# Output pass of an mLSTM and MoE block: most tokens during the last nine expert blocks, the rest joined in expert order

**Trace summary.** The page is one execution under the profiler, slowest core; times in us unless marked ns, Lnnn a source line. Parts: engine busy times, 40 slices in busy tenths (PEclk is TensorE's granted clock), DMA queues, the critical chain, the costliest instruction groups (busy, mean ns, idle before and its releaser), DMA issues.

```text
span 219.2 us, 6057 instructions
## 1 busy us (share of the span) xinstructions
PE 209.7 (96%) x1812; PEld 170.1 (78%) x1822; DVE 162.1 (74%) x491; ACT 139.6 (64%) x326; POOL 93.3 (43%) x130
## 2 busy tenths in 40 slices
PE   7998998899999999999999999999999999997993
PEld 6887855364655555799999999999999999995431
DVE  5989588879687778567679866897779866953180
ACT  2388858899888788765566555755575465551053
POOL 5675970466677773003333343234333333435100
PEclk9999999999999999999999999999999999999999
DMA  6999999991394111410780220201111010000398
GB/s 169 311 392 412 394 177 203 212 203 60 117 327 170 63 52 65 118 36 16 228 279 15 61 59 24 59 25 54 60 34 47 22 30 25 18 24 14 119 352 295
DMA packets 23617, 29.26 MB, mean 133 GB/s; under 512 B 3319, under 2 KB 18687, under 8 KB 23585
## 3 DMA queue, kind: packets, MB, share of 16 engines
q1 hardware_dynamic: 18994, 20.42, 27.8%
q0 software_dynamic: 3424, 8.36, 15.9%
q10 hardware_dynamic: 1168, 0.10, 0.4%
HBM read 19.99 MB, written 9.34 MB: 134 GB/s over the span
## 4 chain that ended last, share of the span: by engine, by line
PE 83%; DVE 7%; issue 3%; DMA 3%; ACT 2%; POOL 1%; DVEq 0%; SPq 0%; POOLq 0%
PE bank L1222 16%; PE head_bank L1222 15%; PE bank L1231 15%; PE head_bank L1180 6%; PE bank L1192 6%; PE bank L1170 5%; PE bank L1052 4%; PE bank L1169 2%; PE bank L1208 2%; PE head_bank L1150 2%; DMA w_sb<-y_tokens 2%; PE head_bank L1296 2%; PE bank L1109 2%; PE head_bank L1078 1%; PE bank L1296 1%
## 5 line engine op out<-in xcount | busy, mean ns | idle before, releaser
L451 POOL DMA_INDIRECT y_tokens<-ffn,idx x39 | 39.1, 1004 | 79.8 <-DVE ffn L1011 78.9
L1231 PE MATMUL bank<-w_sb,dm 128*128 x312 | 41.3, 275 | 0.0
L445 POOL DMA_INDIRECT xs_sorted<-xn,pos x32 | 31.4, 982 | 21.9 <-DVE pos L855 9.3
L1222 PE MATMUL bank<-xsT,wc 128*128 128x128 f32 x320 | 39.1, 275 | 0.0
L1231 PEld LDWEIGHTS bank<-w_sb,dm 128*128 128x128 f32 x312 | 38.0, 192 | 0.2 <-issue 0.2
L1222 PEld LDWEIGHTS bank<-xsT,wc 128*128 128x128 f32 x320 | 37.3, 192 | 0.2 <-issue 0.2
L883 DVE TENSOR_TENSOR cm<-dm,head_bank 128x1024 f32<-128x1024 f32 (+1 forms) x32 | 29.1, 950 | 11.1 <-PE head_bank L1180 10.0
L1222 PE MATMUL head_bank<-xsT,wc 128*128 128x128 f32 x304 | 37.1, 275 | 0.0
L1222 PEld LDWEIGHTS head_bank<-xsT,wc 128*128 128x128 f32 x304 | 35.5, 192 | 0.0
L587 ACT ACTIVATE wc<-w_sb 128x512 f32 x39 | 24.6, 630 | 14.3 <-issue 14.2
L566 ACT ACTIVATE dm<-bank 128x512 f32<-128x512 f32 x48 | 26.9, 596 | 3.8 <-PE bank L1170 3.5
(11 more groups left out here) (192 smaller groups left out, 340.5 us busy)
## 6 DMA issues: line engine op xcount, KB each, us to landing
x_sb<-in_L_attn_x SPq DMA_DIRECT2D x16, 256.0 KB, 4.8
w_sb<-in_L_ffn_w SPq DMA_DIRECT2D x8, 512.0 KB, 8.7
w_sb<-negated_rows POOLq DMA_DIRECT2D x8, 508.0 KB
xs_sb<-xs_sorted SPq DMA_DIRECT2D x13, 192.0 KB, 2.5
xs_sorted<-b_sb SPq DMA_DIRECT2D x1, 2048.0 KB, 10.4
w_sb<-y_tokens SPq DMA_DIRECT2D x8, 256.0 KB, 4.3
out_x<-w_sb SPq DMA_DIRECT2D x8, 256.0 KB, 2.8
y_tokens<-ffn,idx POOLq DMA_INDIRECT x39, 2.3
```

The costliest lines, as they stand in the source:

```text
L445: pool.indirect_dma_start(xs_dram, bass.IndirectOffsetOnAxis(ap=pos[:, t:t + 1], axis=0), xn[:, t, :], None).then_inc(s_scat, 16)
L451: pool.indirect_dma_start(y_dram, bass.IndirectOffsetOnAxis(ap=idx[:, j:j + 1], axis=0), ys_sb[:, j // CH % 2, j % CH, :], None, bounds_ch ...
L1222: last = pe.matmul(bank[2 * (j % 2) + k][:, c * P:(c + 1) * P], wc[:, j % 3, m:m + P], xsT[:, j % 2, :], start=True, stop=True)
L1231: last = pe.matmul(bank[6 + j % 2][:, 0:D], uT[:, j % 2, c, :], w2_sb[:, bass.ds(e * (HC * D) + c * D, D)], start=(c == 0), stop=(c == HC ...
```

**Old kernel.**

| what | value |
|---|---|
| median time of 3 runs | 223.19 us (222.71 to 224.19) |
| profiled execution, its own time | 221.1 us |
| its span | 219.2 us |
| TensorE matmul (PE) busy | 209.7 us, 96% |
| VectorE (DVE) busy | 162.1 us, 74% |
| ScalarE (ACT) busy | 139.6 us, 64% |
| GpSimd (POOL) busy | 93.3 us, 43% |
| granted TensorE clock | 0.999 |

**Reference program.**

```python
xn = _layernorm(x)
s  = attention(xn)            # 4 heads, decay gates, then a layernorm per head times gamma
g  = _silu(moe(xn))           # top-1 of 8 experts, each w1 (128 to 2*512), gate, w2 (512 to 128)
return x + s * g              # x is (16, 256, 128): 4096 tokens of 128 float32
```

**Patch.** The last nine of the 39 blocks (`LATE`) are no longer scattered to `y_tokens`. The read-back, the product with s and the sum with x for all tokens run during blocks 33 to 37 and cover the first 30 blocks' tokens; the places of the other tokens hold zeros in `y_tokens`, so their output rows are first x alone. Of the eight sums with x, three run on GpSimd and five on VectorE; the identity matmuls and ScalarE copies at the end are gone. s is written to `xn`, and s and x are stored side by side in DRAM (`sx_dram`). For each late block, GpSimd gathers s and x in expert order, VectorE computes silu(y)*s + x (`join`), and GpSimd scatters the rows over the output after all eight stores have landed. The normalisation steps go four to a block instead of three, and from block 34 on the weight copy is ScalarE's alone.

```diff
+    LATE = 9
+    JL = NBLK - LATE
+    CL = JL // CH
+    SOLO = 34
+    PRODUCTS_AT = {33: (0, 1, 2), 34: (3, 4), 35: (5, 6), 36: (7,)}
+    ADDS_AT = {34: (1,), 35: (3,), 36: (5, 6), 37: (7,)}
+    POOL_ADDS = (0, 2, 4)
+    JOINS_AT = {37: (0, 1), 38: (2,), 39: (3, 4), 40: (5, 6, 7, 8)}
+    GATHERS_AT = {27: (0,), 28: (1,), 29: (2, 3, 4)}
...
+            sp.dma_start(y_dram.rearrange("(p n) d -> p (n d)", p=P).rearrange("p (m c) -> p m c", c=S),
+                         zeros[:, :].unsqueeze(1).to_broadcast([P, T * D // S, S])).then_inc(s_yz, 16)
+            def s_rows(g):
+                sp.wait_ge(s_norm, NSTEPS * (g + 1))
+                b0, nb = GROUPS[g]
+                for b in range(b0, b0 + nb):
+                    sp.dma_start(sx_t[b][:, :, 0:D], xn[:, 2 * b:2 * b + 2, :]).then_inc(s_sx, 16)
...
             for i in range(NX):
-                sp.wait_ge(s_yst[i], 16 * CH * len(range(i, NCH, NX)))
+                sp.wait_ge(s_yst[i], 16 * CH * len(range(i, CL, NX)))
             for g in range(NPC):
                 sp.dma_start(pairs_of(yg, g), y_t[:, g * TP // 2:(g + 1) * TP // 2, :]).then_inc(s_yg[g], 16)
             for g in range(NPC):
-                sp.wait_ge(s_fina, g + 1)
+                if g in POOL_ADDS:
+                    sp.wait_ge(s_finp, POOL_ADDS.index(g) + 1)
+                else:
+                    sp.wait_ge(s_finv, g + 1 - len([i for i in POOL_ADDS if i < g]))
                 sp.dma_start(out_t[:, g * TP // 2:(g + 1) * TP // 2, :], pairs_of(yg, g)).then_inc(s_out, 16)
             sp.wait_ge(s_out, 16 * NPC)
+            sp.wait_ge(s_fin, 16 * LATE)
...
+            def gather(i):
+                pool.wait_ge(s_idx, (JL + i) // CH + 1)
+                pool.indirect_dma_start(gx[:, i, :], None, sx_dram, bass.IndirectOffsetOnAxis(ap=idx[:, JL + i:JL + i + 1], axis=0),
+                    bounds_check=NTOK - 1, oob_is_err=False).then_inc(s_gx[i], 16)
+            def add_x(g):
+                ts = slice(g * TP, (g + 1) * TP)
+                pool.wait_ge(s_xr, 16 * NPC)
+                pool.wait_ge(s_prod, g + 1)
+                pool.tensor_tensor(yg[:, ts, :], yg[:, ts, :], x_sb[:, ts, :], ALU.add).then_inc(s_finp, 1)
...
+            add_x(0)
+            gather(5)
+            add_x(2)
+            gather(6)
+            add_x(4)
+            gather(7)
+            gather(8)
+            pool.wait_ge(s_out, 16 * NPC)
+            for i in range(LATE):
+                pool.wait_ge(s_late, i + 1)
+                pool.indirect_dma_start(out_rows, bass.IndirectOffsetOnAxis(ap=idx[:, JL + i:JL + i + 1], axis=0),
+                    lz[:, i, :], None, bounds_check=NTOK - 1, oob_is_err=False).then_inc(s_fin, 16)
...
+                h0 = 0 if j >= SOLO else HID
+                act.activation(wc[:, j % 3, h0:H2], w1_sb[:, bass.ds(e, 1), h0:H2], ACT.Copy).then_inc(s_wc, 1)
...
-            for g in range(NPC):
-                act.wait_ge(s_sum, g + 1)
-                act.activation(yg[:, g * TP:(g + 1) * TP, :], bank[g][:, :].rearrange("p (t d) -> p t d", d=D), ACT.Copy).then_inc(s_fina, 1)
...
+            def piece_product(g):
+                ts = slice(g * TP, (g + 1) * TP)
+                dve.wait_ge(s_yg[g], 16)
+                dve.wait_ge(s_norm, NSTEPS * len(GROUPS))
+                dve.tensor_tensor(yg[:, ts, :], yg[:, ts, :], xn[:, ts, :], ALU.mult).then_inc(s_prod, 1)
+            def piece_add(g):
+                ts = slice(g * TP, (g + 1) * TP)
+                dve.wait_ge(s_xr, 16 * NPC)
+                dve.wait_ge(s_prod, g + 1)
+                dve.tensor_tensor(yg[:, ts, :], yg[:, ts, :], x_sb[:, ts, :], ALU.add).then_inc(s_finv, 1)
+            def join(i):
+                dve.wait_ge(s_gx[i], 16)
+                dve.wait_ge(s_ye, JL + i + 1)
+                link(dve.tensor_tensor(lz[:, i, :], lz[:, i, :], gx[:, i, 0:D], ALU.mult))
+                dve.tensor_tensor(lz[:, i, :], lz[:, i, :], gx[:, i, D:2 * D], ALU.add).then_inc(s_late, 1)
...
+                    step(normals)
...
-                        step(normals)
+                        step(normals, 2)
...
+                for g in PRODUCTS_AT.get(j, ()):
+                    piece_product(g)
+                for g in ADDS_AT.get(j, ()):
+                    piece_add(g)
+                for i in JOINS_AT.get(j, ()):
+                    join(i)
...
-            for g in range(NPC):
-                pe.matmul(bank[g][:, :], ident[:, :], x_sb[:, g * TP:(g + 1) * TP, :], start=True, stop=False)
-            for g in range(NPC):
-                pe.wait_ge(s_prod, g + 1)
-                pe.matmul(bank[g][:, :], ident[:, :], yg[:, g * TP:(g + 1) * TP, :], start=False, stop=True).then_inc(s_sum, 1)
```

More of the change, by code:

```diff
@@ L56, in mlstm_moe_block @@
     NSTEPS = 25
-    SQUARES_AT = {1: (0, 1), 8: (2,), 9: (3,), 16: (4,), 17: (5,), 24: (6,), 25: (7,)}
+    SQUARES_AT = {1: (0, 1), 7: (2,), 8: (3,), 12: (4,), 13: (5,), 18: (6,), 19: (7,)}
+    LATE = 9
[6 more added lines that the diff above has]
+    JOINS_AT = {37: (0, 1), 38: (2,), 39: (3, 4), 40: (5, 6, 7, 8)}
+    TOKENS_AT = {CH * c + 1: (c,) for c in range(CL - 1)}
+    TOKENS_AT.update({26: (9, 10), 27: (11,), 28: (12,)})
+    GATHERS_AT = {27: (0,), 28: (1,), 29: (2, 3, 4)}
+    assert JL % CH == 0
     SCAT_AT = [0, 0] + [b for b in range(2, 14) for _ in range(2 if b in (2, 3, 4, 5, 7, 9) else 3)]
@@ L68, in mlstm_moe_block @@
     y_dram = nc.dram_tensor("y_tokens", (NTOK, D), F32).ap()
+    sx_dram = nc.dram_tensor("s_and_x", (NTOK, 2 * D), F32).ap()
+    sx_t = sx_dram.rearrange("(b p k) c -> b p k c", p=P, k=2)
+    out_rows = out.rearrange("b s d -> (b s) d")
     nrow_dram = nc.dram_tensor("negated_rows", (E, H2), F32).ap()
@@ L88, in mlstm_moe_block @@
         w1_sb = sb("w1_sb", [P, E, H2])
-        yg = w1_sb[:, :, :].rearrange("p e h -> p (e h)")[:, 0:T * D].rearrange("p (t d) -> p t d", d=D)
+        yg = xnT[:, :].rearrange("p (t d) -> p t d", d=D)
+        u_flat = u_all[:, :, :, :].rearrange("p t h c -> p (t h c)")
+        gx = u_flat[:, 0:LATE * 2 * D].rearrange("p (i c) -> p i c", c=2 * D)
+        lz = u_flat[:, LATE * 2 * D:LATE * 3 * D].rearrange("p (i d) -> p i d", d=D)
         wc = sb("wc", [P, 3, H2])
@@ L303, in mlstm_moe_block @@
         s_gamma = sem("s_gamma")
+        s_yz = sem("s_yz")
+        s_sx = sem("s_sx")
+        s_gx = [sem(f"s_gx{i}") for i in range(LATE)]
+        s_late = sem("s_late")
+        s_finv = sem("s_finv")
+        s_finp = sem("s_finp")
+        s_fin = sem("s_fin")
         NSMALL = 7
@@ L334, in _ @@
             sp.dma_start(b2_sb[:, :, :], b2.partition_broadcast(P)).then_inc(s_w2, 16)
+            sp.wait_ge(s_zero, 1)
+            sp.wait_ge(s_sc, 9)
+            sp.dma_start(y_dram.rearrange("(p n) d -> p (n d)", p=P).rearrange("p (m c) -> p m c", c=S),
[5 more added lines that the diff above has]
+                    sp.dma_start(sx_t[b][:, :, 0:D], xn[:, 2 * b:2 * b + 2, :]).then_inc(s_sx, 16)
             sp.wait_ge(s_scat, 16 * T)
@@ L345, in _ @@
                         sp.dma_start(pairs_of(x_sb, g), x_pairs[:, g * TP // 2:(g + 1) * TP // 2, :]).then_inc(s_xr, 16)
+                if c == NX + 3:
+                    sp.wait_ge(s_xr, 16 * NPC)
+                    for b in range(B):
+                        sp.dma_start(sx_t[b][:, :, D:2 * D], x_sb[:, 2 * b:2 * b + 2, :]).then_inc(s_sx, 16)
+                if c in (6, 8, 10, 12):
+                    s_rows((c - 6) // 2)
             for i in range(NX):
-                sp.wait_ge(s_yst[i], 16 * CH * len(range(i, NCH, NX)))
+                sp.wait_ge(s_yst[i], 16 * CH * len(range(i, CL, NX)))
             for g in range(NPC):
@@ L446, in _ @@
                                         xn[:, t, :], None).then_inc(s_scat, 16)
-            for j in range(NBLK):
+            def gather(i):
[7 more added lines that the diff above has]
+                pool.tensor_tensor(yg[:, ts, :], yg[:, ts, :], x_sb[:, ts, :], ALU.add).then_inc(s_finp, 1)
+            pool.drain()
+            pool.wait_ge(s_yz, 16)
+            for j in range(JL):
+                if j in (6, 12, 18, 24):
+                    pool.drain()
                 pool.wait_ge(s_ye, j + 1)
@@ L452, in _ @@
                     ys_sb[:, j // CH % 2, j % CH, :], None, bounds_check=NTOK - 1, oob_is_err=False).then_inc(s_yst[j // CH % NX], 16)
+                for i in GATHERS_AT.get(j, ()):
+                    pool.wait_ge(s_norm, NSTEPS * len(GROUPS))
+                    pool.wait_ge(s_sx, 16 * 2 * B)
+                    gather(i)
+            add_x(0)
[10 more added lines that the diff above has]
+                    lz[:, i, :], None, bounds_check=NTOK - 1, oob_is_err=False).then_inc(s_fin, 16)
         @block.scalar
@@ L586, in copy_w @@
                     act.wait_ge(s_h, j - 2)
-                act.activation(wc[:, j % 3, HID:H2], w1_sb[:, bass.ds(e, 1), HID:H2], ACT.Copy).then_inc(s_wc, 1)
+                h0 = 0 if j >= SOLO else HID
```

(42 more changed lines are left out.)

**Effect.** Change in run time: +5.3%.

The changed kernel took 234.56 us (233.33 to 236.11, 10 runs) against 223.17 us (221.01 to 224.19, 10 runs): a ratio of 1.0529, with a 95% interval of 1.0486 to 1.0572. It is 11.4 us slower, where 4.6 us faster was forecast.

A forecast was written before the change was run, and what follows sets the result against it. TensorE was taken to bound the expert loop; removing the 14 us tail, with 1 us delay and nine late scatters, ends the span near 214 to 214.5 instead of 219.2. Forecast 218.6 us, range 215.5 to 222.5.

The forecast's parts named there:

- busy for all of 15 us: Last stage of the expert loop, 180 to 195: TensorE busy throughout and the bound, VectorE with 11.5 us of work.
- 1 us of delay to TensorE: Late expert loop: about 13 VectorE operations in five blocks, some 1.6 us per block, delay TensorE 1 us, y wait included.
- one block of 3.2 us: Expert loop before the change: VectorE could fit 3.2 us between two products while TensorE never paused.
- The new tail: After the loop: last sum near 198.4, store landed near 201.5, nine scatters at 1.27 us, end near 214 to 214.5.
- The gain that was forecast: Whole kernel: old serial tail of about 14 us removed, new tail added, end 4.7 us or so earlier than 219.2.
- The other side that was named: Late loop: all thirteen operations on TensorE's path, 9 us instead of 1, about 226 us; slower given 0.13.

**Why the prediction was wrong.**

**The main cause.** The kernel became slower because the change puts two dependent normalisation steps in a row on VectorE in each of the blocks 2 to 26, right ahead of a register load. VectorE's queue waits for the first step before it lets the second one go, and only then starts the 0.52 us load (304, 190 and 23 ns) that the bias addition needs; before, that load ran behind the 0.6 us gate product. VectorE's cycle per block rose from 2.81 to 3.38 us, and TensorE, which had set the pace, waited for VectorE's weight copy. With only the register load moved ahead of the two steps, the changed kernel took 222.40 instead of 234.56 us; the two steps alone, put into the old kernel, took it from 222.35 to 233.81 us. The period with and without the early load differs by 3.38 minus 2.88, or 0.50 us per block, which is the length of the load within 0.02 us.

**The step that failed first: four normalisation steps to a block were put at nothing.** The prediction's sum has one delay in the expert loop, 1 us for the pieces in the last blocks; it gives no price and no reason for the fourth step, though the diff shows it. The step's own work is small (0.08 us per block with the load moved); its place cost some 12.5 of the 14.4 us that the changed kernel lost between blocks 2 and 27 (1.9 us of them remain with the load moved).

The prediction argued that TensorE, busy for all of 15 us, sets the pace, while VectorE, with 11.5 us of work there, has room. That holds for the old order alone. Between the products of blocks 2 and 27 the windows are (length, then busy PE, PEld, DVE, ACT, POOL) for the kernel before, the changed kernel, and the changed kernel with the load moved ahead:

```profile
97.89:168.03 70.14, 70.14 (x631) 70.14 (x631) 56.42 (x185) 42.94 (x107) 24.50 (x25) 1.00 0.24 76
98.28:182.80 84.52, 78.25 (x641) 73.37 (x640) 63.28 (x210) 43.95 (x109) 24.18 (x25) 1.00 0.36 106
97.55:169.62 72.07, 71.96 (x641) 71.41 (x640) 62.34 (x209) 44.63 (x108) 24.66 (x25) 1.00 0.42 125
```

VectorE's busy share fell from 80% to 75% in the changed kernel, and still it became the limit: what filled the rest was idle time between instructions that depend on each other through the queue. With the load moved ahead nearly the same work fits into 72.1 us.

**The second step that failed: "1 us of delay to TensorE" for the pieces, the wait for y included, was too small.** With the main cause taken out, blocks 33 to 38 still take 4.4 us more than before (18.3 instead of 13.8 us from first to last product). Of that, 3.4 us arise between blocks 33 and 34, where VectorE stands idle for 0.84, 1.12 and 0.68 us ahead of three products whose pieces of y have not landed. With the pieces one block later that wait was gone, and the last product did not move (203.66 against 203.76): thirteen operations of 0.61 us, and 2.4 us of waits of VectorE for GpSimd, told below, took the blocks over what TensorE needs. The prediction also read one block of 3.2 us, in which TensorE did not pause, as room; the next one took 2.5 us, and from block 33 to 38 the mean was 2.8 us, so one late product is no sign of room in five blocks in a row.

In the profile of the changed kernel itself these blocks took 7.8 us more than before; it took 237.8 us, against 234.56 us in the median, so 4.4 us is the better figure for the timed runs. Its chain of waits shows the wait for y at its longest (start, length, what):

```profile
198.52 6.96 DMA xnT<-y_tokens
...
206.25 0.56 DVE dm L1078
...
206.94 2.07 PE bank L1319 x8
```

There the eight read-backs are under way together with four gathers and the first store, and a piece takes 7.2 us (median) from issue to landing (6.1 us with the early register load), where it took 4.3 us after the loop.

**The new tail was nearly right.** The prediction had the last sum with x at 198.4, the first late scatter 3.1 us later, nine scatters 1.27 us apart as two earlier scatters had been, and the end 2.3 us or so behind the last issue. Measured, in GpSimd's timeline of the changed kernel:

```profile
222.14 1.02 POOL L529 DMA_INDIRECT out_x<-u_all,idx  x1 [8.49 <-DVE u_all L1070]
...
231.24 0.98 POOL L529 DMA_INDIRECT out_x<-u_all,idx  x1 [0.30 <-issue]
232.53 0.98 POOL L529 DMA_INDIRECT out_x<-u_all,idx  x1 [0.30 <-issue]
```

The last sum began at 218.42, the first scatter 3.7 us later; they come 1.3 us apart, and the end (235.9) is 3.4 us behind the last issue, where the last scatter of the kernel before landed 2.1 us behind its own. That is 17.5 us from the last sum to the end in place of some 15.9 forecast. From the last gate product to the end it is 15.6 us instead of 21.1, so the tail did give 5.4 us.

**The balance.** With the register load moved ahead, the last gate product still comes 5.6 us late (203.76 against 198.15): the fourth step costs 1.9 us from block 2 to 27, the late blocks cost 4.4 us, and 0.7 us are won in between and before. The new tail gives 5.5 us (203.76 to 219.3 is 15.5, against 21.1). So the span is 219.3 against 219.2, and the time the same as before. The gain that was forecast existed in the tail and was spent on VectorE, most of it in blocks 33 to 38.

**The other side that was named.** The prediction's way to a slower kernel was all thirteen piece operations on TensorE's path, 9 us instead of 1, and 226 us. The time went past even that, by a part of the change that it did not consider.

**What to carry to other kernels.**

An engine's busy share does not say how much may be added: look at what its queue does between instructions. Here a register load that had hidden behind a long instruction came into the open when a semaphore wait on the engine's own last result was put between the two, and went out of sight again when the load was put first. It is worth trying such loads first, and dependent small steps far apart. Work that is moved from a tail into a loop has to be priced at the engine that does it there, with its waits for data that are in flight at that very time.

**What the runs showed of the hardware.**

**A GpSimd sum holds up VectorE.** In the run with the early register load and the pieces one block later (223.64 us), a 128x128 multiplication on VectorE with both inputs in SBUF (L1099), which takes 0.28 us elsewhere, took 1.63 us beside a sum on GpSimd (the two engines' timelines):

```profile
196.51 0.28 DVE L1088 TENSOR_TENSOR ffn<-bank,b_sb 128x128 f32<-128x128 f32 x1
196.71 1.63 DVE L1099 TENSOR_TENSOR u_all<-ffn 128x128 f32<-128x128 f32 x1
```

```profile
196.90 1.27 POOL L504 TENSOR_TENSOR xnT<-xnT,x_sb 128x512 f32<-128x512 f32 x1
```

It ended at 198.34, 0.17 us after GpSimd's sum (198.17). In the changed kernel the same multiplication (L1097 there) took 0.84 us at 206.92, ending 0.15 us after the sum that ran from 206.35 to 207.61, while the gate product at 206.12 and the bias at 206.72, each with one input in PSUM, kept their usual 0.68 and 0.28 us. The Trainium skill's page "SBUF — State Buffer", section "Who interferes with whom", says that a VectorE instruction with two SBUF inputs contends with a GpSimd instruction that reads SBUF, over a shared port pair that is an exclusive lock, and that one with at most one SBUF input, outside the 2-port modes, does not. The ends of these operations agree, and so does the undisturbed bias. So the three sums on GpSimd are no free help to VectorE.

**The register load.** The Trainium skill's page "DMA: Bandwidth & Descriptors", section "Latency and other measured facts", gives a floor of about 600 ns for a `tensor_load`. Here the load of one number from SBUF shows 304 ns (median of 39), and with the two instructions behind it 517 ns; the measurement decides.

**The clock after the stall.** In the profiled execution of the changed kernel TensorE worked 0.08 us of the 3.4 us from 203.60 to 207.00, and from 207.0 to 212.5 the granted clock was 0.50, that is 1.2 instead of 2.4 GHz: a group of 16 matmuls took 3.62 us instead of 1.95. With the early register load TensorE's wait at the same place was 2.0 us, and the clock stayed at 1.00. Windows of that run:

```profile
186.00:192.00 6.00, 4.44 (x40) 4.25 (x39) 3.19 (x7) 3.74 (x7) 3.70 (x4) 1.00 0.96 298
192.00:198.00 6.00, 5.21 (x44) 5.04 (x45) 5.87 (x12) 2.79 (x7) 5.53 (x4) 1.00 0.72 246
```

This half clock is not what the 12.2 us between the two kernels are made of. Over the whole span the mean granted clock was 0.959 in the profiled execution, but 0.965 to 0.978 in the ten timed ones, and 0.963 to 0.973 in the run with the early load. The tail alone, 13.7 us at 0.54, takes some 0.027 off the mean (an estimate from its window). The five timed executions at 0.974 or more took 233.74 us in the median and the other five 234.75 us, so the half clock cost about 1 us there at most (an estimate from these two medians). And the two steps alone cost 11.5 us in the old kernel with the clock at 1.00 throughout.
